# Second and third normalised tile in buffers of their own, two loads issued by ScalarE, a reordered setup, and six layernorm sums on ScalarE

## What was changed

Tiles 1 and 2 are normalised into `q32[0]` and `q32[1]`, which the setup uses only later. ScalarE, not SyncE, issues the loads of the identity and the gate weights. On VectorE the sums of tiles 6 and 7 come ahead of the low part of tile 4, and the quantising of the second block's weight is four pieces in two places; GpSimd dequantises in four pieces, and prepares tiles 8 and 9 after one more low part. For tiles 24 to 29 ScalarE makes the sums of the third layernorm.

```diff
+    squares3 = place("squares3", [P, D], at=at_cd + 14 * 1024)
+    THIRD = range(N - 8, N - 2)
+    def stats3_done(eng, j):
+        if j in THIRD:
+            eng.wait_ge(sm.a_st3, j - THIRD.start + 1)
+        elif j < THIRD.start:
+            eng.wait_ge(sm.d_st3, j + 1)
+        else:
+            eng.wait_ge(sm.d_st3, j + 1 - len(THIRD))
+    def xn1_of(j):
+        return q32[j - 1] if j in (1, 2) else xn1
         load_x(0)
-        sp.dma_start(ident[:, :], io.ident).then_inc(sm.c_ident, 16)
         load_x(1)
-        sp.dma_start(wgf[:, :, 0:E], chunked(io.wg)).then_inc(sm.c_wg, 16)
...
-            four_transposes(pe, bank1(j), xn1).then_inc(sm.p_t1, 1)
+            four_transposes(pe, bank1(j), xn1_of(j)).then_inc(sm.p_t1, 1)
...
+        def sums3(j):
+            m = mv[2][:, j % slots[2], :]
+            n = j - THIRD.start
+            act.wait_ge(sm.d_x2, j + 1)
+            act.wait_ge(sm.a_st3, n)
+            act.activation(squares3[:, :], x2[j % 2][:, :], ACT.Copy, scale=-1.0 / D, accum_out=m[:, 0:1])\
+                .then_inc(sm.a_sum3, 1)
+            act.wait_ge(sm.a_sum3, n + 1)
+            act.activation(squares3[:, :], x2[j % 2][:, :], ACT.Square, bias=m[:, 0:1], accum_out=m[:, 1:2])\
+                .then_inc(sm.a_st3, 1)
...
         def norm1(j):
-            act.wait_ge(sm.p_t1, j)
-            norm(0, j, x_in[j % XR], xn1, sm.a_xn1, sm.g_r1)
+            if j == 3:
+                act.wait_ge(sm.p_t1, 1)
+            elif j not in (1, 2):
+                act.wait_ge(sm.p_t1, j)
+            norm(0, j, x_in[j % XR], xn1_of(j), sm.a_xn1, sm.g_r1)
...
+        act.dma_start(ident[:, :], io.ident).then_inc(sm.c_ident, 16)
+        act.dma_start(wgf[:, :, 0:E], chunked(io.wg)).then_inc(sm.c_wg, 16)
...
         for k in range(LAST + 1):
+            late = scores_of(k - 1) is not None
+            if k - 2 in THIRD and late:
+                sums3(k - 2)
             j = k
             if valid(j):
...
                 act.activation(xc[:, :], x1_of(j)[:, :], ACT.Identity, bias=mv[1][:, j % 4, 0:1], scale=-1.0)\
                     .then_inc(sm.a_xc, 1)
+            if k - 2 in THIRD and not late:
+                sums3(k - 2)
...
         setup("wf scales")
-        lo1(4)
         stats1(6)
         stats1(7)
+        lo1(4)
+        setup("wf8_0")
+        setup("wf8_1")
         lo1(5)
         stats1(8)
         stats1(9)
         lo1(6)
-        setup("wf8")
+        setup("wf8_2")
+        setup("wf8_3")
         lo1(7)
...
-                dve.wait_ge(sm.d_x2, j + 1)
-                stats(2, j, x2[j % 2], sm.d_st3)
+                if j not in THIRD:
+                    dve.wait_ge(sm.d_x2, j + 1)
+                    stats(2, j, x2[j % 2], sm.d_st3)
...
         q_lo(*q_of(1))
+        dequantise_rows(0)
+        dequantise_rows(1)
+        q_lo(*q_of(2))
         rstd1_pair(8)
-        q_lo(*q_of(2))
         q_lo(*q_of(3))
-        pool.wait_ge(sm.d_set, V["wf8"])
-        w = stage[3][:, :, :].rearrange("p c (n k) -> p (c n) k", k=QBLK)
-        pool.tensor_tensor(w, wf8[:, :].rearrange("p (n k) -> p n k", k=QBLK), spread(wstat[1][:, :], C * NB),
-                           ALU.mult).then_inc(sm.g_set, 1)
+        dequantise_rows(2)
+        dequantise_rows(3)
```

More of the change, by code:

```diff
@@ L70, in build @@
         d_x1 d_st1 d_st2 d_st3 d_st4 d_lo1 d_lo2 d_lo3 d_lg d_x2 d_x3 d_xs d_q8 d_amax d_s d_shi
-        p_ch a_sum a_st4 a_xn1 a_xc a_xn4 a_hi1 a_hi2 a_hi3 a_q a_s a_l a_seg
+        p_ch a_sum a_st4 a_sum3 a_st3 a_xn1 a_xc a_xn4 a_hi1 a_hi2 a_hi3 a_q a_s a_l a_seg
         g_r1 g_r2 g_r3 g_r4 g_b4 g_x1b g_xd g_qlo g_x2b s_lo
@@ L362, in build @@
     A = counts("wq0 wq1 k0 k1 k2 k3 wsum v0 wf0 wf1 wf2 wf3 wcn v1 wc0 wc1 gt wc2 wc3 crow row0 row1")
-    V = counts("wgc wq0 wq1 wf8 va0 v0 wf0 wf1 wf2 wf3 va1 mean wc0 wc1 v1 w1g wc2 wc3 cbcol cg")
+    V = counts("wgc wq0 wq1 wf8_0 wf8_1 wf8_2 wf8_3 va0 v0 wf0 wf1 wf2 wf3 va1 mean wc0 wc1 v1 w1g wc2 wc3 cbcol cg")
     T = counts("wgm k0 k1 k2 k3 v0 wf0 wf1 wf2 wf3 v1 wc0 wc1 gt w1g wc2 wc3 crow col row0 cg row1")
-    GS = counts("half mean k01 k23 wf")
+    GS = counts("half mean k01 k23 wf_0 wf_1 wf_2 wf")
     order = [(0, 0), (0, 1)]
@@ L1415, in setup @@
                 then(dve.tensor_scalar(sc, sc, FP6_TO_FP8, None, ALU.mult))
[L1416 to L1421, removed]
+            if what in ("wf8_0", "wf8_1", "wf8_2", "wf8_3"):
+                c = int(what[4])
+                part = slice(c * NB, (c + 1) * NB)
+                dve.tensor_tensor(wf8[:, c * D:(c + 1) * D].rearrange("p (n k) -> p n k", k=QBLK),
+                                  w[:, part, :], spread(rec[:, part], NB), ALU.mult, saturate=False)\
+                    .then_inc(sm.d_set, 1)
             if what in ("wf0", "wf1", "wf2", "wf3"):
@@ L1901, in rstd_of @@
                 stats4_done(pool, j)
+            elif which == 2:
+                stats3_done(pool, j)
             else:
                 pool.wait_ge(d_sem, j + 1)
-            summed = which == 3 and j in SUMMED
+            summed = (which == 3 and j in SUMMED) or (which == 2 and j in THIRD)
             if summed:
@@ L1964, in _, with dequantise_rows @@
         q_lo(*q_of(1))
+        def dequantise_rows(c):
+            pool.wait_ge(sm.d_set, V[f"wf8_{c}"])
+            blk = slice(c * NB, (c + 1) * NB)
+            pool.tensor_tensor(stage[3][:, c, :].rearrange("p (n k) -> p n k", k=QBLK),
+                               wf8[:, c * D:(c + 1) * D].rearrange("p (n k) -> p n k", k=QBLK),
+                               spread(wstat[1][:, blk], NB), ALU.mult).then_inc(sm.g_set, 1)
+        dequantise_rows(0)
+        dequantise_rows(1)
+        q_lo(*q_of(2))
         rstd1_pair(8)
-        q_lo(*q_of(2))
         q_lo(*q_of(3))
-        pool.wait_ge(sm.d_set, V["wf8"])
-        w = stage[3][:, :, :].rearrange("p c (n k) -> p (c n) k", k=QBLK)
-        pool.tensor_tensor(w, wf8[:, :].rearrange("p (n k) -> p n k", k=QBLK), spread(wstat[1][:, :], C * NB),
-                           ALU.mult).then_inc(sm.g_set, 1)
+        dequantise_rows(2)
+        dequantise_rows(3)
         def mix_bias(j):
             pool.wait_ge(sm.p_t3, j + 1)
-            pool.wait_ge(sm.d_st3, j + 1)
+            stats3_done(pool, j)
             if j == 0:
```

## The program it belongs to

```python
x = x + relu(relu(relu(q@Wq+bq) . relu(k@Wk+bk)) / sqrt(512) + mask) @ relu(v@Wv+bv)   # q = layernorm(x), k = v = ctx
x = x + mx_dequant(mx_quant(layernorm(x))) @ mx_dequant(mx_quant(Wf)).T + bf
x = x + layernorm(x) @ W1.T + mean(ctx @ W2.T) + b
# 16 experts: softmax over the tokens, the best 128 tokens of each expert and batch
tok = layernorm(x)[top]
h = relu(relu(tok@w1+b1)@w2+b2)@w3+b3
x = x + scatter_add(h * prob[top])
```

## Baseline

| what | before |
|---|---|
| median of 3 runs | 759.83 us |
| profiled execution, its span | 759.54 us, 757.7 us |
| busy over the span: PE, DVE, ACT, POOL | 93%, 75%, 51%, 57% |
| PE busy of 0 to 20, 20 to 40, 40 to 60, 60 to 80 us | 13.09, 19.42, 19.11, 19.80 us |
| PE busy of 80 to 100, 100 to 200, 200 to 300 us | 20.00, 100.00, 100.00 us |
| PE busy of 300 to 400, 400 to 411 us | 98.17, 10.73 us |
| first transpose on PE starts | 6.80 us |
| key projection on PE | 13.57 to 20.64 us |
| ACT's two sums of one tile, fourth layernorm | 378.29 to 379.85 us |

### One profiled run, no edit

One profiled execution on the slowest core, in us unless ns is written; L12 is line 12 of the kernel. 1 busy time (PEld: TensorE's weight loads), 2 busy tenths in 40 slices (PEclk: granted clock), 3 DMA queues, 4 the chain that ended last, 5 costly groups with the idle time before them and its releaser, 6 DMA issues.

```text
span 757.7 us, 12471 instructions
## 1 busy us (share of the span) xinstructions
PE 706.5 (93%) x4420; PEld 624.2 (82%) x4420; DVE 566.9 (75%) x1006; ACT 388.7 (51%) x592; POOL 431.1 (57%) x599
## 2 busy tenths in 40 slices
PE   6999999999999999999998059999999999999995
PEld 5765888888888888888887047999999999999994
DVE  5786789888888988886897994666666666666661
ACT  5755445454444545344553303656666666666641
POOL 2635788888888888777784704144443333333222
PEclk9999999999999999999999559999999999999998
DMA  9610121221222221110123715388888888887744
GB/s 313 249 29 14 42 84 66 90 72 56 99 71 73 83 78 65 56 58 29 58 85 118 259 55 154 117 240 243 239 233 235 236 243 232 237 244 234 200 85 56
DMA packets 53902, 102.89 MB, mean 136 GB/s; under 512 B 5392, under 2 KB 6480, under 8 KB 53840
## 3 DMA queue, kind: packets, MB, share of 16 engines
q1 hardware_dynamic: 46672, 85.31, 34.1%
q0 software_dynamic: 7168, 16.78, 10.0%
HBM read 76.68 MB, written 25.17 MB: 134 GB/s over the span
## 4 chain that ended last, share of the span: by engine, by line
PE 46%; DMA 20%; issue 17%; DVE 10%; POOL 4%; ACT 2%; POOLq 0%; DVEq 0%; ACTq 0%
PE bank L260 23%; DMA out<-y,ids 19%; PE bank L267 5%; PE banks L619 4%; PE banks L625 3%; PE banks L260 2%; PE banks L629 2%; PE banks L630 2%; DVE pack L1690 1%; DVE left L1700 1%; DVE pos L1692 1%; DVE bn L1350 1%; POOL xd L1994 1%; POOL x L2000 0%; DMA tok<-xn,ids 0%
## 5 line engine op out<-in xcount | busy, mean ns | idle before, releaser
L2055 POOL DMA_INDIRECT out<-y,ids x32 | 76.2, 2380 | 171.1 <-DVE y L1859 166.2
L1362 DVE TENSOR_TENSOR w_l<-w_raw,w_h 128x2048 fp32r<-128x2048 f32 x45 | 103.0, 2289 | 31.5 <-ACT w_h L1054 31.5
L1313 ACT ACTIVATE h<-bank,b 128x512 f32<-128x512 f32 x64 | 44.0, 688 | 106.1 <-PE bank L260 102.9
L1362 DVE TENSOR_TENSOR hT_l<-h,hT_h 128x512 fp32r<-128x512 f32 x64 | 44.2, 691 | 65.4 <-ACT hT_h L1319 65.4
L1054 ACT ACTIVATE w_h<-w_raw 128x2048 fp32r<-128x2048 f32 x48 | 90.6, 1925 | 2.3 <-DMA w_raw<-w 2.3
L1350 DVE BATCH_NORM_STATS2 bn<-x 128x6 f32<-128x512 f32 x119 | 81.9, 688 | 8.2 <-DMA x<-x 5.1
L260 PE MATMUL bank<-tokT_h,w_h 128*128 128x256 f32 x252 | 71.3, 283 | 0.0
L260 PE MATMUL bank<-tokT_l,w_h 128*128 128x256 f32 x252 | 71.3, 283 | 0.0
L260 PE MATMUL bank<-tokT_h,w_l 128*128 128x256 f32 x252 | 71.3, 283 | 0.0
L260 PE MATMUL bank<-hT_h,w_l 128*128 128x256 f32 x240 | 67.9, 283 | 0.0
L260 PE MATMUL bank<-hT_l,w_h 128*128 128x256 f32 x240 | 67.9, 283 | 0.0
(11 more groups left out here) (316 smaller groups left out, 2243.4 us busy)
## 6 DMA issues: line engine op xcount, KB each, us to landing
w_raw<-w SPq DMA_DIRECT2D x48, 1024.0 KB, 6.8
x<-x SPq DMA_DIRECT2D x32, 256.0 KB, 2.7
out<-x SPq DMA_DIRECT2D x32, 256.0 KB, 2.1
xn<-xn SPq DMA_DIRECT2D x32, 256.0 KB, 2.0
mask<-mask_t SPq DMA_DIRECT2D x8, 256.0 KB, 3.1
stage<-wk SPq DMA_DIRECT2D x1, 1024.0 KB, 8.2
stage<-wq SPq DMA_DIRECT2D x2, 512.0 KB, 8.0
stage<-wf SPq DMA_DIRECT2D x1, 1024.0 KB, 10.3
```

Source lines behind the costliest of these rows:

```text
L1313: act.activation(h32[n % 2][:, :], ps_hid[n % 4][:, :], ACT.Relu, bias=bias)
L1362: dve.tensor_tensor(dst, src, hi_part, ALU.subtract).then_inc(sem, 1)
L2055: pool.indirect_dma_start(out=out_rows, out_offset=bass.IndirectOffsetOnAxis(ap=ids[:, r:r + 1], axis=0), in_=y[e % 2][b][:, :], in_offset ...
```

## Expected

TensorE was taken to bound the kernel wherever the change acts. Start 1.1, setup 0.8 and last tiles 0.8 us sum to 2.7 us, or 757.1 us, with a range of 755.3 to 758.9 us.

## On the chip

The kernel needs nearly the same time, 0.27% less.

| | before | after |
|---|---|---|
| median | 759.76 us (758.82 to 759.87, 7 runs) | 757.10 us (756.45 to 757.93, 7 runs) |
| ratio, 95% interval | | 0.9973 [0.9963, 0.9983] |
| span of the profiled execution | 757.7 us | 755.2 us |
| first transpose starts | 6.80 us | 7.06 us |
| key projection starts | 13.57 us | 12.65 us |

The lead of the kernel after grows in three places: 0.92 us at the key projection, 1.86 us at the first `xd`, then nothing until 352 us (1.89 us), and 3.01 us at the top-token search.

What follows compares the result with a forecast made beforehand.

Steps and rivals of the forecast that it cites:

- TensorE bounds the first phase: First phase: TensorE is never idle between 80 and 300 us, so work brought forward should reach the end almost whole.
- The start, forecast at 1.1 us: Start, up to the key projection: 1.1 us counted of 1.7, from own buffers and an earlier second tile.
- ScalarE's two waits for the one buffer: Start: ScalarE waits 0.73 and 0.57 us for a transpose to free the buffer; own buffers take both away.
- The forecast's other term there: Start: two transfers fewer ahead of the second tile on SyncE's queue bring it about 0.4 us forward.
- The forecast's discount: Key projection: its weight matrix's transfer may then be the limit, so only 1.1 us of 1.7 counted.
- The setup, forecast at 0.8 us: Setup: earlier sums of the seventh tile and dequantising in quarters ahead of the values take most of two TensorE waits.
- The wait for the seventh tile: Setup: TensorE waits 0.58 us for the seventh tile's normalisation; most of it and the other wait should go.
- The wait for the low part of the scores: Setup: TensorE waits 0.44 us for the scores' low part; most of it and the other wait should go.
- VectorE as the tight engine: Setup: VectorE becomes tight, as two quarters of the quantising stand ahead of a low part that frees a transpose bank.
- The last tiles, forecast at 0.8 us: Last tiles: six sums of 0.69 us and aggregates of 0.18 us leave VectorE for ScalarE's gap; 0.8 us gained.
- the feared delay of the high parts: Last six tiles: ScalarE's pair of sums delays high parts 0.9 us each, costing 5.4 us; kernel ends at 762.5 us.
- only 0.8 of 1.4 us: Last tiles: 1.4 us of TensorE time are open; GpSimd, busy 13.50 us, keeps its work, so 0.8 us counted.

Runs made afterwards that it cites:

- without the start part: The changed kernel with the one buffer and the two loads on SyncE as before, keeping reordered setup and third layernorm's sums on ScalarE: 757.68 us, ratio 0.9978.
- the start part alone: The kernel before with own buffers for tiles 1 and 2 and the two loads issued by ScalarE, nothing else: 759.66 us, ratio 0.9999.

## Looking back

### Why the prediction was right, and where it was not

**The time.** The kernel was forecast at 757.1 us, 2.7 us faster, and measured at 757.10 us, 2.66 us under the kernel before; a second time it was 2.32 us under. The direction and the size held. That it came out to the tenth is luck: the start was forecast too large, and the two other places gave a little more than forecast. The main cause is in two places, and neither is the start: the reordered setup and the third layernorm's six sums on ScalarE, with everything else left as before, took 757.68 us against 759.46 us, 1.78 us of the 2.32 us that the whole change gained beside it.

**TensorE bounds the first phase, so an earlier start is carried through: held.** In the trace after, TensorE's lead was 1.88 us at 95 us and 1.89 us at 352 us.

**The start, forecast at 1.1 us: the step that failed.** It subtracted ScalarE's two waits for the one buffer, 0.73 and 0.57 us, as if TensorE followed ScalarE there. With own buffers alone the kernel took 759.67 us against 759.31 us, with the two loads moved alone 759.64 us, and with both 759.66 us against 759.47 us: no gain in any. TensorE ran its own list, with six warm-up matmuls between two transposes, at half rate; with own buffers the third tile lay ready 0.9 us before TensorE came to it. The end of a ScalarE wait is worth only what TensorE idles, and that was little. From the start of the gate products to the fourth tile's transposes it is 1.07 us before and 0.81 us after, 0.26 us less. From the first warm-ups to the second tile's transposes it is 1.48 and 1.28 us, but the 0.20 us hang on when the second tile arrives: its sums started at 5.99 us there, and in the four profiles with the old loads in which they started at 5.01 to 5.56 us the step is 1.28 us too. The first tile's sums start at 3.73 us in the trace after and at 3.47 us before, which takes 0.26 us back.

The forecast's other term there was 0.4 us from two transfers fewer ahead of the second tile; only one stood ahead of it. With the loads moved, its sums started at 4.51 us and not at 5.99 us, and TensorE gained nothing by it. The forecast's discount, for a weight matrix that might then arrive too late, wasn't needed: only one profiled execution, that of the reordered setup alone, waited for the matrix, 0.72 us.

In the company of the rest the start part did better: the whole took 757.14 us and the same without the start part 757.68 us, 0.54 us, with overlapping intervals; without the loads it took 757.20 us, without the buffers 757.41 us. The first trace of the whole shows 0.92 us at the key projection. It is a first transpose 0.26 us later and steps from there on that are 1.18 us shorter, and 0.70 us of those are no wait at all: the matmuls doubled their rate during the second warm-ups (1.49 us before, 0.99 us after) and not during the third tile's transposes. In five other kernels, the start part alone among them, these warm-ups also ran at half rate to their end. In all four profiles with the whole change or the whole less one half of the start, and in that of the setup's order alone, they did not. So part of what the traces credit to the start depends on when the rate doubles, and the runs don't settle what sets that moment, nor how much of the 0.54 us is the start's own. Why the buffers could matter where the rate doubles early is argued and fits one trace: in the whole change with the one buffer of before, TensorE waited 0.23 us for the third tile and reached the fourth 0.26 us later, waits that the own buffers take away.

**The setup, forecast at 0.8 us: the size held, one of its two terms did not go as forecast.** The forecast took most of two waits of TensorE, 0.58 us for the seventh tile and 0.44 us for the low part of the scores. The reordering alone gained 0.83 us, and 0.96 us from the key projection to the first loop transpose in the trace of the setup and the sums together. The wait for the seventh tile went, and its transposes came 0.72 us nearer to the key projection (16.83 us behind it before, 16.11 us after). The wait for the low part of the scores stayed and was 0.49 us, since VectorE needs 1.95 us from the scores on, and 1.94 us before. But its end came 0.28 us nearer to the ninth tile's transposes (3.11 us before, 2.83 us after), and the forecast did not name the reason: before, VectorE's low part of the values took 2.16 us while GpSimd's one long dequantising of 3.64 us ran, and VectorE came to the scores 0.92 us after ScalarE had started on them; with the dequantising in quarters it took 0.71 us, and VectorE came after 0.62 us. All eleven profiles agree: 0.86 to 0.92 us with the old setup, 0.62 to 0.63 us with the new one. The weight was dequantised in time as well, which brought its transposes 0.27 us nearer to the ninth tile's (0.70 to 0.43 us), but TensorE waits for the scores' low part behind them either way. VectorE as the tight engine, which was forecast too, cost nothing that the trace after shows.

**The last tiles, forecast at 0.8 us: right in mechanism, a little small.** With the sums alone on ScalarE the kernel gained 0.98 us, and the top-token search started 1.15 us earlier. ScalarE's pair of sums fitted into its gap of 2.23 us and left 0.78 us, so the feared delay of the high parts did not come. The forecast counted only 0.8 of 1.4 us because GpSimd, busy 13.50 of 15 us, keeps its work, and GpSimd does limit these tiles: in two of them it came to the quantised tile 1.38 and 1.37 us after it was ready before the change already, and in the third it comes 1.39 us after it now (391.10 and 392.49 us), where before it had been idle and took it at once. The gain came from that tile and from VectorE's shorter list behind its transposes, where the low part starts 1.58 us after them and not 2.09 us.

### What to carry to other kernels

A wait of the engine that feeds the bound one is worth no more than the idle time it leaves there: look at the gaps of the bound engine itself, and where it fills them with warm-up work, at how long that work really takes. Where a long instruction of GpSimd runs beside VectorE, look at how long VectorE's instructions take meanwhile; here, by the traces, cutting the long one into pieces that end earlier gave back 0.28 us. Take a small change apart and time the parts alone: of four, two carried it, and the two that removed the most visible waits gave nothing alone. And compare single traces only from a common event on: two executions of one kernel can differ by more than the part looked for, as the one with the late weight load did.

### What the runs showed of the hardware

TensorE's matmuls double their rate at a moment that differs by more than 2 us between profiles of nearly the same kernel, counted from the first transpose and after nearly gapless work since 7 us. The same six warm-up matmuls that start about 10 us into the run took 0.83 to 1.49 us. In the whole change with the one buffer they ran fast from the first, 2.91 us after the first transpose (7.26 and 10.17 us); with own buffers alone the third tile's transposes, which end their step 5.36 us after it (6.74 and 12.10 us), still took 1.06 us, against 0.60 us in the kernel after. The two rates are the two levels of its clock, 1.2 and 2.4 GHz, as an estimate from the ratio of the durations, while the granted clock of the window 0 to 20 us reads 1.00 before and after. The Trainium skill, TensorE: Matmul & The Clock Gate, section What's actually happening, says that the clock's watch over the engine's work is "free-running", so that the moment varies between runs, and puts the variation at ±500 ns; the traces agree that it varies, but here by more than that. The early moments all fell to kernels with the reordered setup, though one kernel with it, without the start part, was late; no run explains this.

VectorE's `v_l`, two inputs from SBUF and 512 elements a partition, took 2.16 us while GpSimd's long dequantising ran (37.27 to 40.91 us), and 0.71 us in the kernel after, where GpSimd had all but ended (at 37.79 us, with `v_l` from 37.63 us on). An addition of VectorE with one input from PSUM, beside the same GpSimd instruction, took its usual 0.69 us (37.81 us). The Trainium skill, GPSIMD Engine Reference, section Specifications, says that the two share their SBUF interfaces and that VectorE instructions with two SBUF inputs contend; the rows agree. Of the 1.45 us more, 0.28 us reached TensorE, as `v_l` then held up VectorE's start on the scores.
